# Four rotating banks for the expert output products, tokens read from on-chip memory, refitted orders

## The edit

The output products rotate over four banks, X3 among them. The products of routing weights and tokens (`bc`) read the transposed tokens from the on-chip tensor `f_xT`, into which ScalarE has copied them all along, where the first lane read them from bank X3; the transposes now go to X2 in both lanes. ScalarE waits, before it asks for the rows of a bias (`ke`), until those of the one before have landed. The assumed costs of several steps are changed, and all orders of all engines are fitted anew.

```diff
-OUT_BANKS = ["X1", "X2", "X0"]
+OUT_BANKS = ["X1", "X2", "X3", "X0"]
...
     if k == "ob":
-        return [OUT_BANKS[(s[2] * (NE // EG) + s[3]) % 3]]
-    return {"tr": ["X2" if stage in SECOND else "X3"], "gl": ["X1"], "gt": ["X2"], "qkve": ["X0", "X1", "X2"], "vt": ["X3"],
+        return [OUT_BANKS[(s[2] * (NE // EG) + s[3]) % 4]]
+    return {"tr": ["X2"], "gl": ["X1"], "gt": ["X2"], "qkve": ["X0", "X1", "X2"], "vt": ["X3"],
             "av": ["X0"]}.get(k, [])
...
 def parts(s):
+    slower = 1.08 if s[0] in TAIL else 1.02
+    return [(e, d * slower if e == "pe" else d) for e, d in parts_at_full_clock(s)]
...
-        adds = [("pool", 1.18)] if s[3] else []
+        adds = [("pool", 1.28)] if s[3] else []
...
-        return [("pool", 2.85) if s[3] and stage == "B" else ("dve", 1.25), ("dve", 1.21)]
+        return [("pool", 2.85) if s[3] and stage == "B" else ("dve", 1.6), ("dve", 1.21)]
...
         t, h = s[2:]
-        return [(("A", "kw", t, h), 4.3)] + [(("A", "s", (t - 1) * HP + 4 * h + 3), 0)] * (t > 0)
+        n = [(("A", "kw", t, h), 5.6)] + [(("A", "s", (t - 1) * HP + 4 * h + 3), 0)] * (t > 0)
+        return n + [(("A", "ke", t - 1 + h, 1 - h), 5.3)] * (t + h > 0)
...
-            return [((maker(stage, s[2], e - 4), "bc", s[2], e - 4), 3.3)]
-        return [((stage, "gt"), 6.0)]
+            return [((maker(stage, s[2], e - 4), "bc", s[2], e - 4), 3.8)]
+        return [((stage, "gt"), 7.2)]
...
                         act.wait_ge(bias_out.sem, bias_out.at(b, (t, h)))
+                        act.wait_ge(bias_in.sem, bias_in.before(b, (t, h)))
...
                         v.tensor_tensor(out=xs[:, e % 4], in0=xs[:, e % 4],
-                                        in1=f_xT[:, :] if lane == "G" else bank["X3"][:, :],
-                                        op=ALU.mult).then_inc(x_made[lane].sem, 1)
+                                        in1=f_xT[:, :], op=ALU.mult).then_inc(x_made[lane].sem, 1)
```

The tables of orders, of which the start of TensorE's in the steady loop stands for all (each letter is a kind of step of a stage, a digit repeats it):

```diff
-            "opqopoqpopq2o2p2qoqpqco2pdpdqodpqodeoqopqep2oq2poqaepeopq2f2brs4ftftf4t2fuf3vf2v2gf2vg4vg3vwhxiehiev"
+            "opqopopoqpqoqpoqpoqpqcopodpqodqodpodoqpqe2p2qopqao2qpqe2pqf2bs3fstfrf5tft2fuf5g2vgvg5vwhxveihijvevjv"
```

More of the change, by code:

```diff
@@ L240, in parts, with parts_at_full_clock @@
 def parts(s):
+    slower = 1.08 if s[0] in TAIL else 1.02
+    return [(e, d * slower if e == "pe" else d) for e, d in parts_at_full_clock(s)]
+def parts_at_full_clock(s):
     stage, k = s[:2]
@@ L261, in parts @@
     if k == "ob" and stage in TAIL:
-        adds = [("pool", 1.18)] * (s[3] == 1) + [("dve", .62)] * (s[3] > 1)
+        adds = [("pool", 1.28)] * (s[3] == 1) + [("dve", .62)] * (s[3] > 1)
         if s[3] == NE // EG - 1:
@@ L307, in parts @@
     if k == "bv":
-        return [("pool", 2.85) if s[3] or stage == "B" else ("dve", 1.25), ("dve", 1.21)] + [("dve", .3)] * s[3]
+        return [("pool", 2.85) if s[3] or stage == "B" else ("dve", 1.6), ("dve", 1.21)] + [("dve", .3)] * s[3]
     assert k == "br"
@@ L329, in needs @@
         return [(("Q", "r", s[3]), 0), (("W", "wb"), 0)] + [
-            (("A", "kw", (half - 1) // 4, (half - 1) % 4 // 2), 4.3)] * (s[3] % 2 == 0 and half > 0)
+            (("A", "kw", (half - 1) // 4, (half - 1) % 4 // 2), 5.6)] * (s[3] % 2 == 0 and half > 0)
     elif k == "ss":
@@ L335, in needs @@
         t, p = divmod(s[2], HP)
-        return [(("A", "ss", s[2] // 2), 0), (("A", "ke", t, p // 4), 5.0)]
+        return [(("A", "ss", s[2] // 2), 0), (("A", "ke", t, p // 4), 5.3)]
     elif k == "kw":
         t, h = s[2:]
-        return [(g_step(t, 2 * h + 1), 0)] + [(("A", "ke", t - 1, h), 5.0)] * (t > 0)
+        return [(g_step(t, 2 * h + 1), 0)] + [(("A", "ke", t - 1, h), 5.3)] * (t > 0)
     elif k == "ke":
         t, h = s[2:]
-        return [(("A", "kw", t, h), 4.3)] + [(("A", "s", (t - 1) * HP + 4 * h + 3), 0)] * (t > 0)
+        n = [(("A", "kw", t, h), 5.6)] + [(("A", "s", (t - 1) * HP + 4 * h + 3), 0)] * (t > 0)
+        return n + [(("A", "ke", t - 1 + h, 1 - h), 5.3)] * (t + h > 0)
     elif k == "xl":
@@ L381, in needs @@
     elif k == "ln" and stage == "Q":
-        return [(("Q", "xl"), 3.2)]
+        return [(("Q", "xl"), 4.0)]
     elif k == "ln":
@@ L421, in also @@
     if s[1] == "bc" and n == 0 and s[3] < AHEAD:
-        return [(ends(x, *slot_last(s[3])), 3.3) for x in befores(s[0])]
+        return [(ends(x, *slot_last(s[3])), 3.8) for x in befores(s[0])]
     if s[1] == "bc" and n == 1 and s[3] >= 4:
@@ L469 @@
         "pe": (
-            "a2bac4d4e16f8gdhgdhighi2hdihgdihjihghidihghjidhgkihidighdhjighihdi2ghjhidhgkihidihghidjhgihi2ghjhihg"
-            "kihi2gh2ijhihi2jk"
+            "a2bac4d4e16f8gdhgdhihighihidgihdijghihdhighjdihgkihi2dhghdji2hghi2dhghjdihgkihi2dhghidjhighi2ghjhihg"
+            "kihigih2ijhihi2jk"
         ),
         "dve": (
-            "baca2da2e2ae2a3f7gf3gf2afhfagf2a2f2gfaf3hgf2af2gf2afhfgf2a2gh"
+            "baca2da2e2ae2a2f2af4gfaf3gf2a2f2hgf2af2gf2afhfagf2af2gfafahf3gfgh"
         ),
         "act": (
-            "baca3d2ad2e2fae2fgh16i8jegkjefkjkj2kejgkjefklkjkjejkgkljefkjkgej2kefklj2kjkegjkjlkefkj2kjekgkjelfkjk"
-            "jgjkjklkj2kjkjkjklkl"
+            "ba2ca3d4e2fae2hgh7fh8i8jejgkefkjkjkj2kegkefljkj2kjegk2ljefkj2kjgek2efjljk2jekjgjlkefkj2kjgek2jefljk2"
+            "j2gkjklkjkj2kjkjklkl"
         ),
@@ L485 @@
         "pe": (
-            "klab4c2mc2d16e8fcfgcghfghghchgfgcihfgh2gchgfgihchgfjhgcgfhcghihgfghchgfgihcgfjhghchgfghcighfghfhg2ih"
-            "gfjhgh2fg2ihghgh2ij"
+            "klab4c4md15ede7fcgfcghgfhghcfghcgihgfhghchgfhigcgfhjghgchfcghihgfghchfgighcgfjhgh2cgfghchigfghfhg2ih"
+            "gfjhghfhg2highgh2ij"
         ),
         "dve": (
-            "hijabklcmd2nd2ope6fe4fe2qege2fe3feqeqe2gfe5fe2gefe2fgq"
+            "hijakblcd4mnope7fe3fe4gefeqe2feqeqegefe5fe2ge2fefqg"
         ),
         "act": (
-            "albc4d2emfd2neg16h8fidijdeji2jijifdj2deki2jijfdijikjdejoi2jdfjidejikijfjidijikjdeji3jdfj2idkiej2i2fj"
-            "ijkjijioijijijkjoko"
+            "albc4d2emd2eg14fghgh7idfjideij2i3jfd2ejijkjijidfji2kjdeji2jndfijdejikijojfdi2jikjdejoi2jifdj2idekij2"
+            "i2fjijkji2jijijijkjko2"
         ),
@@ L501 @@
         "pe": (
-            "klkmklmkl2klm2klmamk2b2lmkblbmlkmkc2lmklmlmklkc2kmd9ld4lkmdld2meme4oe3onfo2cgfhgcgfhgchpghfp2hpcgiqh"
-            "gfhrgr2gchrfhgir2crgfjhgrhchgfsrcghrihgfrghcrghfr2ighcgrfhjrghctgfhcghighfgh2fgighugfjhgh2gfgh2gigh2"
-            "ij"
+            "k2l2m2klmk2lklmkmal2mkbklbkbml2bmkmcmclklmklm2klkmklc2mlmd4od6od6e6pe2nofcgfgcpohghgfh2cgpfphgciqhgf"
+            "hr3gcrhfgr2ighcrhgfjr2ghchgfr3cgirhgfrhghcshfgtirgchgfjhgrhgchfghcighfgh2gfghiughjfgh2fg2ihghgh2ij"
         ),
         "dve": (
-            "h3ah2bhcdhdhd2h4i2jejeie2jie2jfe2ke2ml2fleleleglenlfel2ele2lofelel3e2glpqeferste2feue2gefe2h4fg"
+            "h3ahbh2chdhdh2d2h2iji2e2je2ije2jfe2ke2l2mfel3nle2gleloflelel3elefepleqegerslfe2teuefe2ge2fe2h3fhg"
         ),
         "act": (
-            "al4bl2c3lcld2lel2d2g9flg2eg4fghmh7o2nipdijoidjep2jioijidpqjqfq2jdkierji2jfdji2kjdeji2jidjfijdekijsij"
-            "djifikjdjei2jdfijidjikej2i2tfjijkjiuijij2i2jkjl4k"
+            "al4bl2c2lc2l2d2el3d2efmg16hohph6ofnqidjipidejijo2qpjipdijfq2dejikrji2jdfijikjdeji2jfdijidejkji2jdfis"
+            "jikjdeji2jidjfjidkejitji2jfjikjiuji2jijijkjl2kl2"
         ),
         "pool": (
-            "b2ab10c2fc2dcdec3d2egc3d2ced2eb4"
+            "b3ab9cfc2d2c2ec2dgdec3dc2d3e2b4"
         ),
@@ L518 @@
         "pe": (
-            "opopqoqopaqpqopo2pqocp2odq2dpqdoqdpeqobpoqeopqpo2p2oqe2q2pqf3sf3sf3sfrsf5g2tftg6t2huiehjveviv2hivjiv"
-            "jejhv2eikv2ibwjihjievjvjhivkvijejvivlhxij2eihibjekjihiehj2i2kjiej2lbihyjeihjeikjihij2hikijihljimj2hi"
-            "2kjijij2nkl"
+            "o3p2q2poqpqoaopqcpbopd2qoqpdodopqpe2qoqpoqpoqpoqpe2oqf2pf8qfopf3qf2g2sg3sg3srhseihetjtihtjitiej2huke"
+            "ivivbvjijhijv4eijhvjkveiv2jihvlvievjihvjbiejkiwvhjxijejhkiji2jeylibhj2eihjiekijhij2ihijkjihljimjihij"
+            "2ikij2nkl"
         ),
         "dve": (
-            "rar2bjr2krlr2m2rm2r3sctdsdefgst2hsthn2iunwvnv2n2v3on2vxv3yn2cdvondevfvnvgv2pn2hzohniABncn2d2efCgnohn"
-            "hiDpEn2oncnd2efngnon2rh2npinron2orprq"
+            "ar2brjrkr2lm2r2m2r4cd2efs2tstn2tsngntn2h2n2iouwv2xyvnvnv2condvdvefngvnv2pnh2invonv2cvn2vzdAdoneBCDfE"
+            "gnhphirn2con2drdefngnronhnhnpinon2oqrp"
         ),
         "act": (
-            "dp2ap3efpfpfpgpfp2ghbpg2ihqj2sj5tj2scj3sj3kurtjkskt2k3uk2u2ilvgmlghml2m2igl3mgnhmblm2ilglmlwnmgchmlm"
-            "lgmilmlbgnhl2mimglcm2lnmghlxbmilgmyl2mghnlmcmlilmlmnml2molpmlmlmnmpnp2"
+            "dp2ap3ef2pf2p2g2hp4big2j4hj7cij3qj2k5sk3s2rlgmtltghtmusltulmumgulvlmlingmbmhlmligmlngmlhclmilmglmlbg"
+            "hmnwlmlgmnmlimlxcghymlbmilgpml2mgnhlmcml2mimlnpml2molmpml2mnmnp"
         ),
         "pool": (
-            "af2ef10bcd2jg3hghig2bhcghgigkgd2hghbicghd2hibcd2f4"
+            "af2ef9bcfd2jgbgkghcghg2ihd2ghig2bh2gcg2ih2id2bfcd2f3"
         ),
@@ L536 @@
         "pe": (
```

(40 more changed lines are left out.)

## The computation

```python
x = x + attn_a(layernorm(x), ...)
x = x + ffn(layernorm(x), ...)
x = x + attn_b(layernorm(x), ...)
x = x + ffn(layernorm(x), ...)

def ffn(hidden_states, sim_matrix, gates, q_proj, k_proj, v_proj, o_proj):
    rw = _gating(hidden_states, sim_matrix, gates).reshape(b, t, E)
    q = jnp.einsum('btc,ech,bte->bth', hidden_states, q_proj, rw)
    k = jnp.einsum('btc,ech,bte->bth', hidden_states, k_proj, rw)
    v = jnp.einsum('btc,ech,bte->bth', hidden_states, v_proj, rw)
    scores = jnp.einsum('bqh,bkh->bqk', q, k) * scale
    scores = jnp.where(causal[None], scores, -jnp.inf)
    attn = jax.nn.softmax(scores, axis=-1)
    ao = jnp.einsum('bqk,bkh->bqh', attn, v)
    out = jnp.einsum('bth,ehc,bte->btc', ao, o_proj, rw)
    return out
```

## Where the time went without the edit

| | |
|---|---|
| median of 3 executions | 3698.43 us (3691.18 to 3700.2) |
| profiled execution | 3709.31 us, span 3707.5 us |
| mean granted TensorE clock | 0.955 |
| TensorE busy | 3310.2 us (89%) |
| VectorE busy | 2391.3 us (64%) |
| ScalarE busy | 2050.9 us (55%) |
| GpSimd busy | 2023.4 us (55%) |

### Its profile

How to read it: one execution, slowest core, us unless ns; L and a number is a source line. 1 busy time by engine, 2 the same in 40 slices (tenths; PEclk the granted TensorE clock), 3 DMA queues, 4 the chain that set the end, 5 groups by cost and what they waited for, 6 DMA issues and landing times. The chain is left out here.

```text
span 3707.5 us, 67333 instructions
## 1 busy us (share of the span) xinstructions
PE 3310.2 (89%) x18823; PEld 2015.6 (54%) x18823; DVE 2391.3 (64%) x6471; ACT 2050.9 (55%) x5273; POOL 2023.4 (55%) x1880
## 2 busy tenths in 40 slices
PE   5799998999999999999999999999998999977677
PEld 3565756564655656465565646556564655633233
DVE  2533665675657667566766756676675667798884
ACT  4576564655555565555556555555655545544345
POOL 0001354564757556475755657565565756666556
PEclk8889998999999999999999999999999999999799
DMA  6243333322424332242423324242332424221111
GB/s 163 82 146 91 118 97 97 103 87 91 127 73 132 94 104 87 90 126 76 132 89 99 95 92 126 76 132 86 102 95 88 129 77 126 84 64 46 44 48 58
DMA packets 257996, 359.02 MB, mean 97 GB/s; under 512 B 23577, under 2 KB 172442, under 8 KB 240922
## 3 DMA queue, kind: packets, MB, share of 16 engines
q10 hardware_dynamic: 176280, 209.80, 18.0%
q1 hardware_dynamic: 81282, 144.18, 13.7%
HBM read 279.47 MB, written 74.45 MB: 95 GB/s over the span
## 5 line engine op out<-in xcount | busy, mean ns | idle before, releaser
L1784 PE MATMUL bank_X<-FPT,wf 128*128 128x512 f16 x4176 | 996.2, 388 | 62.4 <-POOL FPT L1169 42.4
L1169 POOL TENSOR_TENSOR FPT<-xs,FPT 128x512 f16<-128x512 f32 x464 | 561.0, 1220 | 585.9 <-ACT FPT L1229 585.4
L1784 PEld LDWEIGHTS bank_X<-FPT,wf 128*128 128x128 f16 x4176 | 407.5, 100 | 555.1 <-issue 99.2
L1184 POOL TENSOR_TENSOR xs<-xs 128x512 f32<-128x512 f32 x324 | 417.4, 1288 | 360.4 <-DVE xs L1681 345.3
L1229 ACT ACTIVATE FPT<-xs 128x512 f16<-128x512 f32 x464 | 286.8, 626 | 545.2 <-DVE xs L1669 311.6
L1341 ACT ACTIVATE L<-L,nmx 128x256 f32<-128x256 f32 (+1 forms) x1024 | 480.2, 472 | 75.6 <-DVE nmx L1628 64.5
L1875 PE MATMUL bank_OV<-V,PT 128*128 128x64 f32 x3584 | 479.7, 277 | 37.1 <-ACT PT L1229 33.7
L1875 PEld LDWEIGHTS bank_OV<-V,PT 128*128 128x128 f32 x3584 | 466.7, 198 | 84.5 <-ACT PT L1229 41.6
L1628 DVE CUSTOM_DVE_ANT_0 L<-bank_S,E 128x256 f32<-128x256 f32 (+1 forms) x1024 | 348.7, 386 | 209.1 <-PE bank_S L1854 161.4
L1669 DVE TENSOR_TENSOR xs<-xs,bank_X 128x512 f32<-128x512 f32 x464 | 307.4, 680 | 267.6 <-DMA xs<-routing 222.6
L1229 ACT ACTIVATE PT<-bank_TP 128x512 f32<-128x512 f32 (+1 forms) x512 | 274.6, 536 | 232.4 <-PE bank_TP L1864 229.4
(11 more groups left out here) (289 smaller groups left out, 5275.8 us busy)
## 6 DMA issues: line engine op xcount, KB each, us to landing
E<-bias_scratch ACTq DMA_DIRECT2D x128, 1024.0 KB, 4.9
xs<-routing SPq DMA_DIRECT2D x464, 256.0 KB, 3.4
bias_scratch<-G ACTq DMA_DIRECT2D x128, 512.0 KB, 4.7
QT<-routing SPq DMA_DIRECT2D x48, 256.0 KB, 3.2
res_a<-in_L_attn_a_X ACTq DMA_DIRECT2D x15, 256.0 KB, 3.8
out<-res_z ACTq DMA_DIRECT2D x13, 256.0 KB, 4.4
bias_scratch<-E SPq DMA_DIRECT2D x2, 1024.0 KB, 7.4
routing<-rwT SPq DMA_DIRECT2D x29, 32.0 KB, 2.3
```

Of the source, the lines that this page charges most:

```text
L1169: v.tensor_tensor(out=xparts[:, e % 4, 1], in0=xs[:, e % 4], in1=xparts[:, e % 4, 0], op=ALU.subtract).then_inc(lo_pool[lane].sem, 1)
L1184: v.tensor_tensor(out=to, in0=to, in1=xs[:, part_of(t, q)], op=ALU.add).then_inc(out_adds[g]["pool"].sem, 1)
L1784: last = mm(to, w(i), xv(j), start=start and n == 0, stop=stop and n == 2)
```

## A guess before measuring

TensorE was taken to bound the steady part, busy 203.57 of 220 us, so only its idle time could shrink. Steady passes give 18 us and the tail 8, together 26 off 3698, so 3672 us, range 3630 to 3710.

## Measured

The edit cost 2.7% of the run time.

The kernel after takes 3797.89 us (3793.05 to 3805.03, four executions) against 3699.31 us for the kernel before: a ratio of 1.0274, with a 95% interval of 1.0255 to 1.0292. It is slower by 98.6 us, where the forecast was 26 us faster. The profiled execution has a span of 3796.5 us, 89.0 us more than that of the kernel before, at nearly the same mean clock (0.953 and 0.955).

What follows compares the result with a forecast made beforehand.

Steps and rivals of the forecast that it cites:

- Reading the tokens from on-chip memory hardly changes the product: Products of routing weights and tokens: 681 ns with a bank operand, 693 ns with both in memory, 3310 ns at worst.
- VectorE, two thirds busy, is not on the path: Products of weights and tokens on VectorE: some 0.01 us more is nothing on the path.
- 1.5 us off each steady pass: Twelve steady passes: about 1.5 us less of TensorE's 16.4 us idle in each, giving 18 us.
- 8 us off the tail: Tail, where TensorE is bound more loosely: about 8 us gained of some 120 us idle.
- The fourth bank by itself is worth little.: Steady part: TensorE waited only 4.7 us in 1980 us for VectorE's weighting to empty a product bank.
- VectorE and GpSimd disturbing each other: Steady passes: VectorE's memory products and GpSimd's work conflict, each pass grows 2 us, 3722 us; slower by over 0.3%: 0.19.
- ScalarE stalling at its added wait: Steady passes: ScalarE stalls awaiting previous bias rows, each pass grows 2 us, 3722 us; shares the 0.19 chance of slower.

## Looking back

### Why the prediction was wrong

**The main cause.** The products of routing weights and tokens now have both operands in on-chip memory, and such a VectorE product stands still while a GpSimd instruction that reads memory runs. Its mean over 464 instances went from 680 to 1063 ns, while the 162 of them that met no such instruction took 684 ns. With that operand alone changed in the old kernel, the time was 3824.06 us, 125.8 us over it; the whole change lost 98.6 us. With GpSimd's work made small in the steady passes, the same operand cost 15.3 us.

The Trainium skill says in "SBUF — State Buffer", section "Who interferes with whom": "A DVE instruction with two SBUF inputs contends with a GpSimd instruction that reads SBUF", and in its section "Summary: rules for kernel authors" that of such a pair the second one to issue is blocked until the first has finished. The trace agrees: a product begun 0.31 us after GpSimd's instruction took 2.58 us and ended 0.55 us after it, and one that met no GpSimd instruction took 0.69 us.

**"Reading the tokens from on-chip memory hardly changes the product": this is the step that failed.** The forecast took 693 ns, the median of the 48 tail products that already had both operands in memory, and kept their longest, 3310 ns, as a risk only. Those durations have two kinds, undisturbed and halted, and a median shows only the commoner. The kernel before also had the mean: 49.9 us for 48 instances, 1056 ns, beside 680 ns with a bank operand. An estimate from these, 376 ns times 464, is 174 us more for VectorE; measured were 176.6 us. That it comes so close is partly luck, since the 48 stand in the tail and most of the 464 don't. But VectorE's loss could have been priced from the trace of the kernel before, where the forecast put it at 0.01 us a product.

**The forecast held that VectorE, two thirds busy, is not on the path: wrong too.** The product is the first link of a chain from VectorE to ScalarE's high half, GpSimd's low half and TensorE, and other links of TensorE stand behind it in VectorE's queue. With the read alone changed, TensorE's waits in nine passes rose from 35.6 to 56.3 us for the low halves, and from 16.4 to 54.8 us for the attention's row maxima. GpSimd was halted in turn: its subtraction grew from 1220 to 1366 ns there, and to 1324 ns in the kernel after.

**The forecast's sum was 1.5 us off each steady pass and 8 us off the tail by the refit: not borne out.** With a replacement that never waits (679 ns) in the place of the product, the whole time was 3704.07 us with the new orders and banks against 3690.15 us with the old ones. In the traces a pass took 215.8 against 216.1 us and the tail 464.1 against 464.8 us, and the trace with the new orders is of a fast execution, 12.1 us under their median. Where the product does wait, orders and banks together recover part of it: 3797.89 us for the whole change against 3824.06 us for the read alone, 26.2 us. The new orders removed one wait (for the copy of the probabilities, 25.0 to 3.5 us in nine passes) and made others: for the row maxima TensorE waits 34.9 us, with the waiting product and with its replacement alike, where it waited 16.4 us before.

**"The fourth bank by itself is worth little."** Right in that no gain shows. TensorE's waits for a bank that VectorE had still to weight even rose, over the whole span from 6.1 to 26.6 us, and to the same 26.6 us in the kernel with the new orders and no waiting products: they come with the new orders and banks.

**The other side.** The forecast named VectorE and GpSimd disturbing each other as the way to slower, with 2 us a pass and 3722 us. The mechanism was right and its size and chance (19%) too small: the pass grew by 7.9 us with the read alone and by 4.9 us in the kernel after. The other half of that sentence, ScalarE stalling at its added wait, was not measured by itself; with the orders and banks it is part of the 13.9 us that all but the waiting product cost together.

### What to carry to other kernels

Before an operand is moved from a bank into on-chip memory, look at what GpSimd does in the meantime: in these traces a VectorE product with two operands in memory cost about its own time plus what was left of GpSimd's reading instruction, and GpSimd paid likewise. Price such an instruction by its mean in the stretch where it will stand, and never by its median; a longest time of several times the median is the sign to look at the timeline. Ask what the freed bank brings in return: here the read from memory alone cost 125.8 us, and the fourth buffer with refitted orders gave back 26.2 us of that.

### What the runs showed of the hardware

The halt is whole and goes both ways. Of the 464 products with both operands in memory, 216 began while GpSimd was reading, and nine in ten of these ended 546 to 554 ns after its instruction, however long that had still to run. GpSimd's subtraction took 2.14 us beside a VectorE product of two memory operands, and 1.17 us alone.

A sum over groups of 8 of 128x512 elements takes 679 ns, as long as the product with a bank operand, and none of 464 took over 689 ns beside GpSimd's work. The Trainium skill, "SBUF — State Buffer", section "Who interferes with whom", has this operation among those that never contend on this chip; the trace agrees.

GpSimd's fills, which read nothing, took 166 us of the 1980 us in which the products with both operands in memory kept a mean of 685 ns. Over that whole trace 121 of these products overlapped a fill and no reading instruction; they took 683 ns on average and 695 ns at most. The Trainium skill, in the same section of "SBUF — State Buffer", says that such a product does not contend with an instruction of GpSimd that only writes, and the trace agrees.

GpSimd's share mattered more than its 55% of busy time suggests: with its work made small in twelve passes, the kernel with the bank read fell from 3700.22 to 3553.51 us, and a pass from 217.0 to 203.5 us. The parts left out also shorten its own chain to TensorE, so this isn't the price of contention alone.
